# A graph attention kernel: its four compute engines' calls in another order, and TensorE's idle products ahead of the first projection left out

## The edit

No call computes anything else than before; no function is changed. TensorE's list drops its 46 idle products ahead of the first projection (in eight groups) and four later groups (two of 4 in `idle_attention`, two of 3 in `idle_between`); two groups of 4 in `idle_between` and the 16 of `idle_output` stay. The rest of its list comes in another order, and so do the lists of ScalarE, VectorE and GpSimd. TensorE's part of the diff is whole; of the others the openings and part of VectorE's end are shown.

```diff
@@ -684,30 +684,20 @@
                                   jt == 0 and tt == 0, jt == NT - 1)
                 last.then_inc(sums_psum, 1)
 
-            idle_first(8)
-            idle_first(8)
-            idle_nodes(0, 6)
-            idle_nodes(1, 8)
-            idle_scales(4)
-            idle_scales(4)
             spread_first_vectors()
-            idle_first(4)
             make_hT(0)
-            idle_first(4)
             first_row()
             project_first(0)
             project_first(1)
+            project(0, 1, 0)
             weigh(1)
-            project(0, 1, 0)
-            idle_attention(4)
             weigh(2)
             weigh(3)
             project(0, 1, 1)
             feature_rows(0)
             transposes(0, 0)
-            idle_attention(4)
+            project(0, 2, 0)
             spread(1)
-            project(0, 2, 0)
             transposes(0, 1)
             project(0, 2, 1)
             feature_columns(0)
@@ -718,11 +708,9 @@
             feature_rows(1)
             project(0, 3, 0)
             feature_columns(1)
-            idle_between(3)
+            spread(3)
             transposes(1, 0)
-            idle_between(3)
             idle_between(4)
-            spread(3)
             idle_between(4)
             transposes(1, 1)
             attention(1, 0)
@@ -730,41 +718,41 @@
             project(0, 3, 1)
             project(1, 0, 0)
             transposes(2, 0)
+            out_project(0, 0)
             spread(4)
-            out_project(0, 0)
             transposes(2, 1)
             attention(2, 0)
             project(1, 0, 1)
-            project(1, 1, 0)
             attention(2, 1)
             spread(5)
             transposes(3, 0)
             out_project(0, 1)
+            project(1, 1, 0)
+            project(1, 1, 1)
             transposes(3, 1)
             attention(3, 0)
+            project(1, 2, 0)
+            spread(6)
+            transposes(4, 0)
             attention(3, 1)
-            project(1, 1, 1)
-            transposes(4, 0)
+            project(1, 2, 1)
+            transposes(4, 1)
             out_project(0, 2)
-            spread(6)
-            transposes(4, 1)
+            project(1, 3, 0)
+            transposes(5, 0)
+            spread(7)
             attention(4, 0)
+            attention(4, 1)
+            transposes(5, 1)
+            project(1, 3, 1)
             out_project(0, 3)
-            project(1, 2, 0)
-            attention(4, 1)
-            project(1, 2, 1)
-            transposes(5, 0)
-            project(1, 3, 0)
-            spread(7)
-            transposes(5, 1)
+            transposes(6, 0)
             attention(5, 0)
             attention(5, 1)
-            transposes(6, 0)
-            project(1, 3, 1)
+            spread(8)
+            transposes(6, 1)
             out_project(1, 0)
-            transposes(6, 1)
             attention(6, 0)
-            spread(8)
             attention(6, 1)
             transposes(7, 0)
             out_project(1, 1)
@@ -1015,22 +1003,22 @@
             first_column(0)
             weights_hi(1)
             values_hi(0, 0, 0)
-            values_hi(0, 0, 1)
-            first_column(1)
             leaky(0, (0, 1))
             exps(0, (0, 1))
+            values_hi(0, 0, 1)
+            values_hi(0, 1, 0)
+            first_column(1)
             leaky(0, (2, 3))
             exps(0, (2, 3))
-            values_hi(0, 1, 0)
             weights_hi(2)
+            values_hi(0, 1, 1)
             feature_rows(0)
             prob_hi(0, 0)
             prob_hi(0, 1)
             prob_hi(0, 2)
-            values_hi(0, 1, 1)
+            prob_hi(0, 3)
             values_hi(0, 2, 0)
             weights_hi(3)
-            prob_hi(0, 3)
             values_hi(0, 2, 1)
             feature_columns(0)
             leaky(1, (0, 1))
...
@@ -1464,8 +1452,8 @@
             first_node_statistics(0)
             first_node_statistics(1)
             first_node_shifts(0)
+            split_avec()
             first_node_shifts(1)
-            split_avec()
             weigh_first()
             split_first_wa()
             lo_hT(0, 0)
@@ -1473,30 +1461,30 @@
             make_mask(0)
             make_mask(1)
             masked(0, 0)
+            rows_with_edges(0)
+            maximum(0, 0)
+            split_own_wa()
+            values_lo(0, 0, 0)
             masked(0, 1)
-            rows_with_edges(0)
             rows_with_edges(1)
-            values_lo(0, 0, 0)
-            maximum(0, 0)
+            inverse(0, 0)
+            normalise_rows(0, (0, 1))
             values_lo(0, 0, 1)
+            values_lo(0, 1, 0)
+            maximum(0, 1)
+            split_wa()
             node_statistics()
-            maximum(0, 1)
-            inverse(0, 0)
-            split_own_wa()
-            split_wa()
-            normalise_rows(0, (0, 1))
             inverse(0, 1)
             normalise_rows(0, (2, 3))
-            values_lo(0, 1, 0)
+            values_lo(0, 1, 1)
             feature_lo(0)
             prob_lo(0, 0)
+            prob_lo(0, 1)
             masked(1, 0)
-            prob_lo(0, 1)
+            prob_lo(0, 2)
+            prob_lo(0, 3)
             masked(1, 1)
-            prob_lo(0, 2)
-            values_lo(0, 1, 1)
             values_lo(0, 2, 0)
-            prob_lo(0, 3)
             values_lo(0, 2, 1)
             maximum(1)
             masked(2, 0)
...
@@ -1596,16 +1584,16 @@
             elu_lo(7, 1)
             prob_lo(8, 0)
             prob_lo(8, 1)
+            prob_lo(8, 2)
+            prob_lo(8, 3)
             out_scalars(1, 0)
-            prob_lo(8, 2)
             out_scalars(1, 1)
-            prob_lo(8, 3)
             masked(9, 0)
             masked(9, 1)
             elu(8, 0)
+            elu(8, 1)
             maximum(9, 0)
             maximum(9, 1)
-            elu(8, 1)
             out_values_lo(1, 0)
             out_values_lo(1, 1)
             inverse(9, 0)
@@ -1615,34 +1603,34 @@
             prob_lo(9, 0)
             prob_lo(9, 1)
             prob_lo(9, 2)
+            prob_lo(9, 3)
             ffn_statistics(0, 0)
-            prob_lo(9, 3)
             scale_y(0, 0)
             new_x(0, 0)
             new_statistics(0, 0)
             elu(9, 0)
             ffn_statistics(0, 1)
             new_shifts(0, 0)
+            elu_lo(9, 0)
             scale_y(0, 1)
-            elu_lo(9, 0)
             new_x(0, 1)
             lo_h3T(0, 0)
             new_statistics(0, 1)
+            new_shifts(0, 1)
+            relu_lo(1, 0)
             elu(9, 1)
-            relu_lo(1, 0)
-            new_shifts(0, 1)
             elu_lo(9, 1)
-            message_lo(0, 0)
             ffn_statistics(1, 0)
             lo_h3T(0, 1)
             scale_y(1, 0)
+            new_x(1, 0)
+            relu_lo(1, 1)
+            own(0, 0)
+            new_statistics(1, 0)
+            message_lo(0, 0)
             message_lo(0, 1)
-            own(0, 0)
-            relu_lo(1, 1)
             message_lo(0, 2)
-            new_x(1, 0)
             message_lo(0, 3)
-            new_statistics(1, 0)
             ffn_statistics(1, 1)
             new_shifts(1, 0)
             scale_y(1, 1)
...
@@ -1788,70 +1776,71 @@
             def zero_featrow():
                 nc.gpsimd.memset(featrow[1][:, :].bitcast(F32), 0.0).then_inc(ids_made, 1)
 
+            zero_featrow()
             first_node_scales(0)
             first_node_scales(1)
             weights_lo(0)
             weights_lo(1)
             weights_lo(2)
             node_scales()
+            normalise_nodes()
             split_late(0)
             split_late(1)
-            normalise_nodes()
             split_late(2)
             weights_lo(3)
-            zero_featrow()
+            split_late(3)
             elu_less(0, 0)
-            split_late(3)
             elu_less(0, 1)
...
```

More of the change, by code:

```diff
@@ L1041, in _ @@
             exps(1, (2, 3))
-            feature_rows(1)
             elu_exp(0, 0)
             elu_exp(0, 1)
+            feature_rows(1)
+            leaky(2, (0, 1))
             feature_columns(1)
-            values_hi(0, 3, 0)
             prob_hi(1, 0)
             prob_hi(1, 1)
-            leaky(2, (0, 1))
+            leaky(2, (2, 3))
             prob_hi(1, 2)
+            prob_hi(1, 3)
+            adjacency_float(0)
             elu_hi(0, 0)
-            leaky(2, (2, 3))
-            elu_hi(0, 1)
@@ L1054, in _ @@
-            prob_hi(1, 3)
             exps(2, (0, 1))
             exps(2, (2, 3))
+            values_hi(0, 3, 0)
             leaky(3, (0, 1))
+            elu_hi(0, 1)
+            values_hi(0, 3, 1)
+            leaky(3, (2, 3))
+            prob_hi(2, 0)
+            prob_hi(2, 1)
             elu_exp(1, 0)
-            values_hi(0, 3, 1)
+            elu_exp(1, 1)
             exps(3, (0, 1))
[L1061 to L1064, removed]
@@ L1065, in _ @@
             exps(3, (2, 3))
+            values_hi(1, 0, 0)
             prob_hi(2, 2)
```

(189 more changed lines are left out.)

26 lines of the change are left out of this document (9 added, 17 removed).

## What the kernel has to compute

```python
h = jnp.maximum(_layernorm(x), 0.0)                    # x [16, 512, 256]
# layer 0: graph attention, 4 heads, then one output head
Wh = jnp.einsum('bnf,hfo->bhno', h, W)                 # W [4, 256, 256]
e = f1[:, :, :, None] + f2[:, :, None, :]              # f1, f2 = Wh . a
e = jnp.where(e > 0, e, 0.01 * e)
attn = softmax(jnp.where(adj > 0, e, -1e9))            # adj [512, 512]
h = elu(attn @ Wh)                                     # heads side by side: [.., 1024]
out = elu(the same attention on h with W_out [1024, 256])
y = jnp.maximum(out @ w1 + b1, 0.0) @ w2 + b2 + out
x = x + _layernorm(y) * ln_gamma + ln_beta
# layer 1: messages over the graph
h = jnp.maximum(_layernorm(x), 0.0)
x = x + deg[None, :, None] * (h @ Wi.T + b) + einsum('ij,bjo->bio', adj, h @ Wj.T)
```

## Baseline

| | |
|---|---|
| time, median of 3 runs | 199.23 us (199.06 to 199.29) |
| profiled execution, its own time | 199.12 us |
| span of its slowest core | 197.2 us (all cores 195.7 to 197.2) |
| granted TensorE clock | 1.00 on every core |
| PE busy | 187.1 us, 95% |
| DVE busy | 142.3 us, 72% |
| ACT busy | 135.1 us, 69% |
| POOL busy | 107.7 us, 55% |

### One profiled run, no edit

How to read it: one execution, slowest core, us unless ns; L and a number is a source line. 1 busy time by engine, 2 the same in 40 slices (tenths; PEclk the granted TensorE clock), 3 DMA queues, 4 the chain that set the end, 5 groups by cost and what they waited for, 6 DMA issues and landing times. The chain is left out here.

```text
span 197.2 us, 3772 instructions; the slowest of 8 cores (195.7 to 197.2 us)
## 1 busy us (share of the span) xinstructions
PE 187.1 (95%) x1279; PEld 169.5 (86%) x1279; DVE 142.3 (72%) x379; ACT 135.1 (69%) x284; POOL 107.7 (55%) x152
## 2 busy tenths in 40 slices
PE   4999999999999999999999999999978999999994
PEld 4988878788998898989988989899967998899694
DVE  1589699889778194496599576379575997798652
ACT  3427759959999984789999959864498446713410
POOL 4222079744255757673536886556686547945600
DMA  4899200089400000003004000204400000000033
GB/s 107 242 259 312 98 0 0 5 250 78 128 2 0 0 5 0 0 2 109 1 0 100 10 0 14 94 3 80 134 3 0 0 0 3 0 0 3 0 108 106
DMA packets 8802, 11.13 MB, mean 56 GB/s; under 512 B 968, under 2 KB 6736, under 8 KB 8656
## 3 DMA queue, kind: packets, MB, share of 16 engines
q1 hardware_dynamic: 8784, 10.90, 20.9%
HBM read 9.85 MB, written 1.05 MB: 55 GB/s over the span
## 5 line engine op out<-in xcount | busy, mean ns | idle before, releaser
L1296 DVE TENSOR_TENSOR pT_lo<-banks,pT_hi 128x512 fp32r<-128x512 f32 x40 | 26.5, 683 | 10.0 <-ACT pT_hi L820 10.0
L892 ACT ACTIVATE p<-p,nm 128x512 f32<-128x512 f32 x40 | 28.5, 721 | 1.1 <-DVE nm L1279 1.1
L1254 DVE CUSTOM_DVE_ANT_0 q<-mask,banks,some 128x512 f32<-128x512 bf16 x36 | 25.1, 743 | 4.4 <-issue 2.1
L1689 POOL TENSOR_TENSOR h_lo<-yb,h_hi 128x512 fp32r<-128x512 f32 x14 | 18.0, 1293 | 14.4 <-ACT h_hi L820 14.4
L820 ACT ACTIVATE pT_hi<-banks 128x512 fp32r<-128x512 f32 x40 | 22.6, 598 | 4.1 <-PE banks L554 3.6
L1684 POOL TENSOR_SCALAR yb<-yb 128x512 f32<-128x512 f32 x20 | 12.5, 629 | 22.1 <-ACT yb L917 22.1
L554 PE MATMUL banks<-ident,p 128*128 128x128 f32 x144 | 19.5, 276 | 0.4 <-DVE pT_lo L1296 0.4
L917 ACT ACTIVATE yb<-banks 128x512 f32<-128x512 f32 x20 | 11.4, 594 | 11.4 <-PE banks L415 11.4
L871 ACT ACTIVATE p<-q,f1col 128x512 f32<-128x512 f32 x28 | 18.6, 721 | 0.1
L413 PE MATMUL banks<-Wo_hi,h_hi 128*128 128x256 f32 x64 | 18.4, 287 | 0.0
L554 PEld LDWEIGHTS banks<-ident,p 128*128 128x128 f32 x144 | 16.1, 140 | 2.5 <-DVE pT_lo L1296 1.3
(11 more groups left out here) (218 smaller groups left out, 607.5 us busy)
## 6 DMA issues: line engine op xcount, KB each, us to landing
p<-adj SPq DMA_DIRECT2D x2, 512.0 KB, 7.8
xb<-x SPq DMA_DIRECT2D x2, 512.0 KB, 10.6
p<-L_gnn_W_out SPq DMA_DIRECT2D x1, 1024.0 KB, 13.2
turned_heads<-W_heads_turned SPq DMA_DIRECT2D x1, 768.0 KB, 11.3
xa<-x SPq DMA_DIRECT2D x2, 256.0 KB, 4.3
y<-L_gnn_W_heads SPq DMA_DIRECT2D x2, 256.0 KB, 7.5
yb<-L_gnn_W_heads SPq DMA_DIRECT2D x2, 256.0 KB, 11.2
xa<-adj_turned SPq DMA_DIRECT2D x1, 512.0 KB, 5.3
```

Of the source, the lines that this page charges most:

```text
L892: nc.scalar.activation(p[:, t, :], p[:, t, :], ACT.Exp, bias=nm[:, n % 2, t:t + 1], accum_out=rsum[:, t:t + 1]).then_inc(unit_exp, 1)
L1254: nc.vector.tensor_tensor_reduce(out=q[:, t, :], in0=mask[:, t, :], in1=psum("row", n)[:, :], scale=some[:, t:t + 1] if n else 1.0, scalar ...
L1296: tt(pT[1][:, jt, :], psum(tr_step(n), jt)[:, :], f32(pT[0][:, jt, :]), ALU.subtract).then_inc(probs_lo, 1)
L1689: tt(lo, part, f32(hi), ALU.subtract).then_inc(elu_lo_made, 1)
```

## A guess before measuring

PE was taken to set the end, busy for 187.1 of 197.2 us. From 199.23 us, opening +0.4, tail -0.3 and full middle +0.5 us gave 199.8 us, range 197.8 to 202.3.

## Measured

Run time went up by 3.8%.

The changed kernel takes 206.54 us (median of 10 runs, 205.69 to 207.57), the kernel before 199.00 us (10 runs): ratio 1.0378, interval 1.0355 to 1.0402. It is 7.5 us slower, and outside the predicted range.

What follows compares the result with a forecast made beforehand.

Steps and rivals of the forecast that it cites:

- The direction: Whole kernel: slower at 0.46, faster 0.37, same 0.17.
- the sum: Whole kernel: 199.23 + 0.4 (opening) - 0.3 (tail) + 0.5 (full middle) = 199.8 us.
- one or two calls that come too early: Full middle: new orders bring one or two calls too early for their input, +0.5 us.
- the other side: Opening's waits hide the slow stretch, 14 products and tail waits saved in full: about 197.7 us; faster held at 0.37.
- The opening: Before the full middle: 2.7 us delay, less 1.5 us of products and 0.8 us of waits, net +0.4 us.
- TensorE's slow first microseconds: Opening: about 5.5 us at half pace from near 12 us falls on real work, a delay of about 2.7 us.
- most of it is given back: Opening: 14 later idle products dropped return 1.5 us, waits around them some 0.8 us.
- A new order in the full middle can only keep or lose time, +0.5 us: PE from 46 to 135 us waits for hardly anything, so reordering cannot gain there; put at +0.5 us.
- The tail, -0.3 us: Tail: VectorE's four pT_lo in a row shorten a PE wait of 0.7 us, some 0.3 us gained.

## Looking back

### Why the prediction was wrong

**The outcome in one sentence.** The changed kernel is 7.5 us slower (206.54 against 199.00 us), and the largest cause is that the new orders put GpSimd's calls beside VectorE calls on which TensorE waits: with many of those GpSimd calls cut to a few columns the changed kernel took 202.8 us, 2.1% over the kernel before, while the same cut left the kernel before at its time (198.57 us, ratio 1.0006). That is 3.4 of the 7.5 us.

**The direction, right for the wrong weights.** Slower was held the likeliest at 0.46, with 199.8 us and a range of 197.8 to 202.3 us. That the sign came out is luck in part: the sum was a mere 0.6 us above the kernel before, and 0.5 us of it stood for one or two calls that come too early, where the runs show GpSimd holding VectorE up. (The sum for the other side, 199.23 - 1.5 - 0.3 + 0.2 us, comes to 197.6 us and not 197.7.)

**The opening: right in kind, too small for the new order.** The forecast was that, with 60 idle products gone, TensorE's slow first microseconds fall on real work and that most of it is given back: +0.4 us. The kernel before with just those 60 products dropped took 0.7 us more (ratio 1.0037), near the forecast; but between its first two units, where 6 of the 14 later idle products had stood, only 0.2 us came back, where the forecast's 0.11 us for each makes 0.66 us. In the changed kernel the first unit's attention started 0.45 us later and the second unit's 0.92 us later in the slowest cores, 1.1 and 1.7 us in the mean over all eight. Products of 258 columns took 0.42 us each until 15.9 us and 0.28 us from there on, the steps from start to start being 0.215 and 0.12 us: the levels of 1.2 and 2.4 GHz, with TensorE mostly idle ahead of the slow stretch. The Trainium skill, page "TensorE: Matmul & The Clock Gate", section "What's actually happening", has it that "the default state is throttled, and activity releases the throttle"; the trace agrees for the first stretch.

**A second slow stretch: not forecast.** The new order runs three weigh calls in one row, 24 products of 2 columns from 20.28 to 23.09 us. PE is busy for 5.00 of 5.00 us from 20 to 25 us, and yet the granted clock falls to half at 22.8 us. In the profiled executions this happened on every core of the changed kernel, on 6 of 8 with the 46 products put back ahead of the first projection, and on none in the kernel before or in the kernel before without idle products, which run them as 8 and 16 with full-width products between. Its price is small beside the rest: with the 46 products back, the cores whose clock fell were 0.7 to 1.3 us later at the second unit's attention than the two whose clock did not, and over ten executions of the changed kernel the cores that kept the full clock took 202.4 us in the mean and the others 203.3 us, against 196.4 us in the kernel before. Putting the 46 products back brought the time from 206.54 to 204.64 us (the intervals of the two ratios overlap; the means over all cores and executions are 203.2 and 201.6 us); why they are worth more in the new order than the 0.7 us of all 60 in the old one stays open.

**"A new order in the full middle can only keep or lose time, +0.5 us": right in kind, far too small.** This is the step that failed. From the second to the ninth unit's attention the kernel before takes 89.1 us and the changed one 92.8 us, on each of the eight cores: 3.7 us lost, not 0.5. PE's rows showed the middle full in the kernel before, and it was taken that a full engine has slack behind it, so that one or two calls come too early at most. It had little: its suppliers ran just ahead. VectorE's busy time went from 142.3 to 151.9 us with the same instructions, since a call of 0.16 us took up to 1.21 us and four of 0.42 us took 3.13 us when GpSimd worked beside them. With GpSimd's calls cut in both kernels that stretch took 89.0 and 89.7 us: 3.1 of the 3.7 us are gone, and what is left, 0.6 us, has the uncut GpSimd calls still in it. The Trainium skill, page "SBUF — State Buffer", section "SBUF: two separate sides", says of the ports that VectorE and GpSimd share, for a VectorE call with two inputs in SBUF beside a GpSimd call that reads SBUF, that whichever starts first holds them "for the whole instruction; the other fully blocks". The trace agrees: nm, both of whose inputs are sn in SBUF, started at 64.72 us behind GpSimd's second h_lo and ended at 65.93 us, that h_lo at 65.91 us.

**The tail, -0.3 us: the two waits went as forecast, the rest of the tail was not in the sum.** The forecast named PE's wait of 1.32 us for oh_lo and had VectorE's four pT_lo in a row shorten the wait of 0.7 us ahead of it, at the ninth unit. The wait of 0.7 us is gone and the one for oh_lo went from 1.32 to 0.95 us; the waits for the tenth unit's normalised p grew from 0.47 us to 0.72 and 0.78 us and took about as much back. From the ninth unit's attention to the first ffn_down the changed kernel is 0.5 us quicker all the same, on every core. From there to the first gather it is 1.2 us slower (24.6 against 23.4 us, with GpSimd's calls cut too); PE's waits there, for y, h_lo and yb, add up to 1.1 us where they were 0.4 us. Which calls cause this was not tried.

**The stores: not in the sum.** The new end of VectorE's list has its first two results behind the last message_lo and three own calls, at 196.05 us, so that all eight stores stand one behind another in SyncE's queue, the last four issued in 1.93 us. The end came 6.15 us after the start of the last gather in the slowest core, 5.3 us in the mean over the cores, in place of 4.2 us; with VectorE's last 18 calls in their old order it was 4.2 us again in the slowest core and the kernel took 205.55 us, 1.0 us less. This could be read from the order of the calls alone.

**What stays open.** With GpSimd's calls cut, the 46 products back and the old end, the kernel took 201.69 us, not the 199.7 to 201.2 us that the three causes promise. The middle and the end kept their gains, the opening did not: the second unit's attention started 1.2 us later than in the kernel before with the same cut (means over the cores), as late as without the 46 products. In each of its four executions the slowest core had a lowered mean clock, 0.975 or 0.983. How the remaining 0.6 us of the middle divides among single calls was not tried.

### What to carry to other kernels

An engine that is full for 90 us is a reason to check how far ahead its suppliers run, and a reordering of four in-order lists is priced by what newly runs at the same time, not by the calls moved: put every small VectorE call on the path beside what GpSimd does then. The kernel before already had one such case, an nm of 1.20 us beside an h_lo, in place of 0.16 us, and it can be found ahead of time from a group whose longest call is many times its median:

```profile
L1279 DVE SCALAR_TENSOR_TENSOR nm<-sn x12: 160/162/1198, 18.5 to 144.7; 128x4 f32<-128x4 f32 x8, 128x2 f32<-128x2 f32 x4
```

(min, median and longest in ns, first and last start.) Moving a single GpSimd call away doesn't help where the next one slides into its place: with one call of 3.1 us (p and beta added) moved to its old place the kernel took 207.25 us, not less. And results should be written as they come, so that their stores do not queue up behind the last product.

### What the runs showed of the hardware

- The granted clock fell to half behind 24 products of 2 columns although PE had no pause there, on all 8 cores of the changed kernel's profiled execution. With the same 24 in a row it did not fall on 2 of 8 cores once 46 idle products stood ahead; 16 of them in a row, in the old order, did not bring it down on any core.
- A VectorE cast of 4 elements a partition stood for 2.62 us (0.30 us alone) beside a GpSimd subtraction and two memsets, to the end of the second memset, so GpSimd calls that only write hold it up too. Calls that read banks and one operand from SBUF were not lengthened (0.74 and 0.68 us in both kernels).
- VectorE's p<-p,rinv took 0.83 to 0.84 us beside GpSimd calls of one input and up to 1.52 us beside one of two (0.47 us alone).
- The record of the granted clock reads 1.00 until its first change: in the changed kernel it shows 1.00 from 10 to 15 us, where the products are at half pace.
- Seven units of ten, some 90 us of work on five engines, took the same time on all eight cores within 0.12 us (89.1 us before, 92.8 us after), so a loss of some tenths in such a stretch can be read from one profiled execution as long as the clock does not fall in it (94.5 in place of 93.1 us on the cores where it did); the opening and the end can't, as they differ by up to 1.7 us between cores.
